# All of x ahead of the first weights in a state-space layer with a quantised feed-forward, with a new order on every engine

## What was changed

In the list of loads unit 0 stands behind all four chunks of x. On TensorE the four chunks are transposed one after another, with fewer matmuls of ones, and the first unit is multiplied with the high parts of all four before the low parts. ScalarE squares all four chunks ahead of the first split, but makes the first half of a constant table (`mv_rows(0)`) behind the first square; VectorE norms all four chunks ahead of the first low part; GpSimd makes the rows of a constant (`unit_rows`) first of all and takes the four reciprocal roots ahead of the first split. From there on, the same calls stand in a new order on all four compute engines to the end of the program; about 1,300 changed lines of the diff are such moves, of which a few are shown. No call is new, none is gone, save 50 matmuls of ones (98 before, 48 after).

```diff
 # SP, loads
             load_x(1)
-            load_unit(0)
             load_x(2)
             load_x(3)
+            load_unit(0)
             load_unit(1)
 # TensorE
             norm_rows()
-            keep_going(banks[3], 16)
+            keep_going(banks[3], 14)
             x_channels(0)
-            keep_going(banks[3], 6)
+            keep_going(banks[3], 5)
             x_channels(1)
-            keep_going(banks[3], 30)
+            x_channels(2)
+            keep_going(banks[3], 5)
+            x_channels(3)
             first_hi(0)
             first_hi(1)
-            keep_going(banks[3], 14)
+            first_hi(2)
+            first_hi(3)
             first_lo(0)
             first_lo(1)
-            x_channels(2)
-            first_hi(2)
             first_lo(2)
-            x_channels(3)
-            keep_going(banks[3], 8)
-            first_hi(3)
             first_lo(3)
             steps(0)
             steps(1)
-            item(0, 2)
             steps(2)
             steps(3)
+            item(0, 2)
             item(0, 3)
...
             hid_tokens(0, 2)
+            scores(0)
             item(1, 2)
             item(1, 3)
             hid_tokens(0, 4)
-            scores(0)
 # ScalarE
             square_x(0)
+            mv_rows(0)
             square_x(1)
-            h_hi(0)
-            h_hi(1)
-            split_unit(0)
             square_x(2)
             square_x(3)
+            h_hi(0)
+            split_unit(0)
+            h_hi(1)
             h_hi(2)
+            h_hi(3)
             split_unit(1)
             w_dt_hi()
-            h_hi(3)
-            mv_rows(0)
+            split_unit(2)
+            decay_rates()
             tap(0, "h0")
-            split_unit(2)
 # VectorE
             x_normed(0)
             x_normed(1)
+            mean_square_x(2)
+            mean_square_x(3)
+            x_normed(2)
+            own_doubled()
+            x_normed(3)
             h_lo(0)
-            mean_square_x(2)
             h_lo(1)
-            mean_square_x(3)
-            own_doubled()
-            x_normed(2)
             h_lo(2)
-            x_normed(3)
             h_lo(3)
 # GpSimd
+            unit_rows()
             rows_above()
             x_rstd(0)
             x_rstd(1)
-            triangle()
-            split_unit(0)
             x_rstd(2)
             x_rstd(3)
-            triangles_bf16()
+            split_unit(0)
+            split_unit(1)
             w_dt_lo()
-            split_unit(1)
             split_unit(2)
```

More of the change, by code:

```diff
@@ L941, in _ @@
             item(1, 8)
+            hid_tokens(1, 0)
             item(1, 9)
+            item(1, 10)
+            y_diag(0, 0)
             y_past(0, 1)
-            item(1, 10)
-            hid_tokens(1, 0)
+            item(1, 11)
             hid_tokens(1, 1)
-            y_diag(0, 0)
-            item(1, 11)
             item(2, 0)
-            hid_tokens(1, 2)
             item(2, 1)
             y_channels(0, 0)
+            hid_tokens(1, 2)
+            scores(1)
             item(2, 2)
+            decay_logs(1, 0)
+            hid_tokens(1, 4)
             y_diag(0, 1)
-            decay_logs(1, 0)
-            scores(1)
             item(2, 3)
-            hid_tokens(1, 4)
-            hid_tokens(1, 5)
             item(2, 4)
-            decay_logs(1, 1)
             project_out(0, 0)
             y_channels(0, 1)
+            decay_logs(1, 1)
             project_out(0, 1)
+            item(2, 5)
             decay_logs(1, 2)
+            hid_tokens(1, 5)
+            item(2, 6)
+            hid_tokens(1, 6)
+            hid_tokens(1, 3)
+            y_past(1, 0)
             decay_logs(1, 3)
-            item(2, 5)
-            item(2, 6)
+            item(2, 7)
             project_out(0, 2)
-            item(2, 7)
-            y_past(1, 0)
-            hid_tokens(1, 6)
             item(2, 8)
-            hid_tokens(1, 3)
+            item(2, 9)
+            item(2, 10)
+            y_diag(1, 0)
             hid_tokens(1, 7)
-            item(2, 9)
+            hid_tokens(2, 0)
             project_out(0, 3)
-            item(2, 10)
-            hid_tokens(2, 0)
-            y_diag(1, 0)
             item(2, 11)
@@ L992, in _ @@
             decay_logs(2, 0)
+            decay_logs(2, 1)
             hid_tokens(2, 4)
+            item(3, 5)
             hid_tokens(2, 5)
-            item(3, 5)
+            decay_logs(2, 2)
             y_diag(1, 1)
-            decay_logs(2, 1)
-            decay_logs(2, 2)
             item(3, 6)
@@ L1055, in _ @@
             item(g5, 1)
-            y_diag(3, 1)
+            y_channels(3, 0)
+            scores(4)
             y_past(3, 1)
-            scores(4)
-            y_channels(3, 0)
             item(g5, 2)
+            decay_logs(4, 0)
             hid_tokens(4, 4)
-            decay_logs(4, 0)
             item(g5, 3)
             y_channels(3, 1)
+            item(g5, 4)
+            project_out(3, 0)
+            hid_tokens(4, 5)
             decay_logs(4, 1)
-            item(g5, 4)
-            hid_tokens(4, 5)
             decay_logs(4, 2)
-            project_out(3, 0)
+            item(g5, 5)
+            project_out(3, 1)
             hid_tokens(4, 3)
-            project_out(3, 1)
-            item(g5, 5)
+            decay_logs(4, 3)
             item(g5, 6)
-            decay_logs(4, 3)
+            hid_tokens(4, 6)
             item(g5, 7)
@@ L1081, in _ @@
             item(g5, 10)
-            hid_tokens(4, 7)
             hid_tokens(g5, 0)
             y_past(4, 0)
+            hid_tokens(4, 7)
+            item(g5, 11)
             y_diag(4, 0)
+            item(g6, 0)
             hid_tokens(g5, 1)
-            item(g5, 11)
-            item(g6, 0)
+            y_past(4, 1)
+            hid_tokens(g5, 2)
             item(g6, 1)
-            hid_tokens(g5, 2)
-            y_past(4, 1)
             item(g6, 2)
+            hid_tokens(g5, 4)
+            scores(g5)
             decay_logs(g5, 0)
+            y_diag(4, 1)
             y_channels(4, 0)
-            y_diag(4, 1)
-            scores(g5)
-            hid_tokens(g5, 4)
             item(g6, 3)
@@ L1506, in _ @@
             hi("p", 1, 0)
+            hi("p", 1, 1)
+            tap(0, "h6")
             silu(0, "B")
-            tap(0, "h6")
-            hi("p", 1, 1)
+            silu(0, "C")
             hi("p", 1, 3)
             tap(0, "h7")
-            silu(0, "C")
+            hi("p", 1, 2)
             weights()
-            hi("p", 1, 2)
+            silu(0, "h4")
+            split_bc(0)
+            silu_gate(0, 1)
+            tap(1, "h0")
             hi("p", 1, 4)
-            silu_gate(0, 1)
@@ L1531, in _ @@
             tap(1, "h3")
+            x2_hi(0, 3)
+            hi("p", 1, 8)
+            x2_hi(0, 4)
+            tap(1, "B")
             silu(1, "h1")
[L1533 to L1536, removed]
             silu(1, "h2")
             silu(1, "h3")
+            decays(0, 0)
             tap(1, "C")
-            decays(0, 0)
+            own_hi(0, 0)
+            hi("p", 1, 7)
             decays(0, 1)
+            hi("p", 2, 0)
@@ L1542, in _ @@
+            tap(1, "h4")
+            decays(0, 2)
             m_hi(0, 0)
-            x2_hi(0, 4)
-            hi("p", 1, 8)
-            tap(1, "h4")
-            m_hi(0, 1)
[L1547 to L1552, removed]
+            tap(1, "h5")
+            hi("p", 2, 1)
+            decays(0, 3)
+            hi("o", 0, 1)
+            x2_hi(0, 5)
+            m_hi(0, 1)
             silu(1, "B")
-            silu(1, "C")
@@ L1598, in _ @@
-            x2_hi(1, 3)
-            scale_part(0)
-            decays(1, 2)
-            x2_hi(1, 4)
-            m_hi(1, 1)
+            x2_hi(1, 3)
+            scale_part(1)
+            hi("o", 0, 3)
+            widen_pick(0)
+            x2_hi(1, 4)
+            decays(1, 2)
+            tap(2, "h4")
+            own_hi(1, 0)
+            zero_terms_hi()
+            m_hi(1, 1)
+            hi("p", 2, 5)
+            decays(1, 3)
+            tap(2, "h5")
+            silu(2, "h1")
             hi("p", 2, 8)
+            silu_gate(2, 0)
@@ L1635, in _ @@
+            tap(3, "h0")
+            x2_hi(2, 0)
+            hi("p", 3, 3)
+            hi("p", 3, 2)
+            m_hi(1, 2)
+            ffn_hi(1)
+            tap(3, "h1")
+            hi("o", 1, 0)
+            x2_hi(2, 1)
+            x2_hi(2, 2)
+            tap(3, "h2")
+            y_hi(1, 0)
             hi("p", 3, 4)
-            x2_hi(2, 1)
+            past_scores_hi(2)
+            silu(2, "h7")
+            tap(3, "h3")
             m_hi(1, 3)
-            tap(3, "h2")
-            silu(2, "h7")
@@ L1640, in _ @@
-            y_hi(1, 0)
-            past_scores_hi(2)
             hi("p", 3, 6)
-            tap(3, "h3")
-            hi("o", 1, 2)
             tap(3, "B")
             silu(3, "h0")
+            hi("o", 1, 2)
             tap(3, "C")
-            x2_hi(2, 2)
             decays(2, 0)
+            m_hi(2, 0)
```

(202 more changed lines are left out.)

877 lines of the change are left out of this document (402 added, 475 removed).

## The program it belongs to

```python
h = x * rsqrt(mean(x * x, -1) + EPS) * norm_w
proj = einsum('bsd,od->bso', h, in_proj_w)          # gate, hBC, dt
hBC = silu(causal_conv(hBC, conv_w, conv_b))        # heads' inputs, B, C
dt = softplus(dt + dt_bias)
y = scan in chunks of 128 (M @ hid_dt inside a chunk, C @ state from the chunks before) + D_res
y = group_rms_norm(y * silu(gate)) * gnorm_w
x = layernorm(x + (x + y @ out_proj_w.T))
x = layernorm(x + (silu(x @ gate_w) * (x @ up_w)) @ down_w)   # weights dequantised from int32
```

## The kernel as it stood

| what | before |
|---|---|
| time, three runs | median 450.11 us (449.35 to 506.19) |
| profiled execution | 449.27 us, span 447.3 us |
| granted TensorE clock | 0.994 to 0.998 on the eight cores |
| busy share: PE, DVE, ACT, POOL | 97%, 82%, 83%, 85% |
| chain that ended last | PE 81%, POOL 5%, DVE 5%, issue 4%, ACT 2%, DMA 1% |
| PE waits of 24 to 300 us | 0.9, 0.7 and 0.3 us, one of each |
| mean of the split of a unit | ACT L1232 1.05 us, POOL L2826 2.14 us |
| slices of 11 us, DMA | 202, 230, 188, 164 GB/s in the first four |

### Its profile

The page is one execution under the profiler, slowest core; times in us unless marked ns, Lnnn a source line. Parts: engine busy times, 40 slices in busy tenths (PEclk is TensorE's granted clock), DMA queues, the critical chain, the costliest instruction groups (busy, mean ns, idle before and its releaser), DMA issues.

```text
span 447.3 us, 9136 instructions; the slowest of 8 cores (446.0 to 447.3 us)
## 1 busy us (share of the span) xinstructions
PE 432.6 (97%) x3163; PEld 251.8 (56%) x3163; DVE 365.1 (82%) x626; ACT 372.8 (83%) x600; POOL 378.5 (85%) x285
## 2 busy tenths in 40 slices
PE   8899999999999999999999999999999999899994
PEld 7854554455555555555555555555555555557683
DVE  3479987889879986997879768985988999987773
ACT  3699999899898899899998999989889899835340
POOL 4658858897999979999999999998999999994450
PEclk9999999999999999999999999999999999999999
DMA  8766853762629318646444675454545354138100
GB/s 202 230 188 164 197 189 103 236 205 78 210 99 297 117 55 252 220 118 213 145 141 113 192 236 189 154 190 134 197 143 171 121 172 147 51 107 317 48 16 24
DMA packets 24382, 71.35 MB, mean 160 GB/s; under 512 B 6020, under 2 KB 7086, under 8 KB 24338
## 3 DMA queue, kind: packets, MB, share of 16 engines
q1 hardware_dynamic: 24338, 70.78, 50.6%
HBM read 70.09 MB, written 0.67 MB: 158 GB/s over the span
## 4 chain that ended last, share of the span: by engine, by line
PE 81%; POOL 5%; DVE 5%; issue 4%; ACT 2%; DMA 1%; POOLq 0%; DVEq 0%; SPq 0%; ACTq 0%
PE bank L492 22%; PE bank L494 22%; PE bank L493 22%; PE bank L644 5%; POOL wr L2826 2%; PE bank L488 1%; DVE hid L1997 1%; POOL x L2842 1%; PE bank L693 1%; PE bank L619 1%; PE bank L772 1%; POOL hid L2913 1%; DVE btmp L1997 1%; DMA nw<-norm_w 1%; POOL x2f L2913 1%
## 5 line engine op out<-in xcount | busy, mean ns | idle before, releaser
L2826 POOL TENSOR_TENSOR wr<-wst,wr 128x1024 bf16<-128x1024 f32 x104 | 220.5, 2137 | 19.3 <-ACT wr L1232 19.3
L1997 DVE SCALAR_TENSOR_TENSOR hid<-bank,cparam,hid 128x511 f32<-128x511 f32 (+2 forms) x192 | 141.3, 744 | 30.8 <-ACT hid L1261 28.3
L1232 ACT ACTIVATE wr<-wst 128x1024 bf16<-128x1024 f32 x104 | 107.8, 1051 | 4.1 <-PE bank L494 4.1
L492 PE MATMUL bank<-hT,wr 128*128 128x512 bf16 (+1 forms) x304 | 108.9, 363 | 0.4 <-DVE hid L1997 0.3
L493 PE MATMUL bank<-hT,wr 128*128 128x512 bf16 (+1 forms) x304 | 109.0, 362 | 0.0
L494 PE MATMUL bank<-hT,wr 128*128 128x512 bf16 (+1 forms) x304 | 108.9, 362 | 0.0
L2842 POOL TENSOR_TENSOR x<-x2f,x 128x512 bf16<-128x512 f32 x48 | 58.5, 1222 | 7.6 <-ACT x L1333 7.5
L1261 ACT ACTIVATE hid<-bank,cparam 128x512 f32<-128x512 f32 x64 | 49.5, 774 | 11.4 <-PE bank L494 10.4
L494 PEld LDWEIGHTS bank<-hT,wr 128*128 128x128 bf16 x304 | 29.7, 98 | 32.1
L492 PEld LDWEIGHTS bank<-hT,wr 128*128 128x128 bf16 x304 | 29.7, 98 | 32.0 <-DVE hid L1997 2.3
L493 PEld LDWEIGHTS bank<-hT,wr 128*128 128x128 bf16 x304 | 29.8, 98 | 29.2
(11 more groups left out here) (294 smaller groups left out, 958.2 us busy)
## 6 DMA issues: line engine op xcount, KB each, us to landing
wst<-w_in SPq DMA_DIRECT2D x72, 512.0 KB, 4.3
wst<-w_out SPq DMA_DIRECT2D x32, 512.0 KB, 4.4
fst<-wgu SPq DMA_DIRECT2D x8, 512.0 KB, 6.7
wst<-wgu SPq DMA_DIRECT2D x6, 512.0 KB, 4.1
fw<-sgu SPq DMA_DIRECT2D x4, 512.0 KB, 8.2
wst<-wdn SPq DMA_DIRECT2D x4, 512.0 KB, 6.1
fst<-wdn SPq DMA_DIRECT2D x3, 512.0 KB, 3.5
hid<-x SPq DMA_DIRECT2D x4, 256.0 KB, 5.1
```

The costliest lines, as they stand in the source:

```text
L492: pe.matmul(out_ap, a_hi, b_hi, start=first, stop=False)
L1232: act.activation(wr[:, 0, n % RS, :], wst[:, r % RW, :], ACT.Copy).then_inc(S["act_Wh"], 1)
L1997: dve.scalar_tensor_tensor(out=o, in0=src, scalar=cparam[:, g, i, 3 - d:4 - d], in1=o, op0=ALU.mult, op1=ALU.add).then_inc(S[("dve_tap1", ...
L2826: pool.tensor_tensor(wr[:, 1, n % RS, :], wst[:, RAW_AT["unit", n] % RW, :], wr[:, 0, n % RS, :], ALU.subtract).then_inc(S["pool_Wl"], 1)
```

## On the chip

The edit saved 0.6% of the run time.

| | before | after |
|---|---|---|
| time, median | 449.78 us (four runs, lowest 449.35) | 446.92 us (446.70 to 447.20, four runs) |
| ratio to before | 1 | 0.994, 95% interval 0.9926 to 0.9954 |
| profiled execution | 449.27 us, span 447.3 us | 447.10 us, span 445.2 us |
| granted TensorE clock, mean of a core | 0.994 to 0.998 | 0.988 to 0.997 |
| first unit's last product ends, mean of cores (slowest) | 21.67 us (22.19) | 19.80 us (20.50) |

What follows compares the result with a forecast made beforehand. The prediction took TensorE to bound the kernel, busy 99.88 of 100 us in the middle. From 450.1 us it took 2.3 for the start and 0.2 for the orders behind it, giving 447.6 us, range 444.6 to 450.6.

Steps and rivals of the forecast that it cites:

- TensorE bounds the kernel, so an earlier start moves the end one for one.: Behind the first item's last products TensorE runs back to back, so the end moves with that point, 2.3 us earlier.
- The table half holds ScalarE and with it the last chunk.: In the start, the 1.90 us table half waits for GpSimd's constants, ends near 8.8 us; three squares end near 11.1.
- The sum for the first unit's last product: 19.8 us.: In the start, waits up to the last chunk's transposes near 14.4 us, then 5.4 us of products: 2.3 us before 22.1.
- GpSimd's constants were put at 6.9 us: In the start, constants ending at 5.76 us before get three selects of 0.87 us with their memset in front.
- The doubling of the own chunk: In the start, VectorE's doubling takes 1.12 us, between the third and fourth chunks' norms of 0.74 us each.
- the fourth chunk's norm, put at 13.9 us: In the start, fourth root near 11.9 us, then VectorE's two norms and one doubling end by about 13.9 us.
- 12 times 0.45: First unit on TensorE: sixteen high and eight low products for each of four chunks take 5.4 us.
- In the middle there are only about 2 us to win; a further 0.2.: Behind the start, new orders can add or remove waits; about 2 us are winnable, and 0.2 us gain is counted.
- The strongest way to slower, late entries in the new order.: Late entries ahead of TensorE's work make each group wait 1 to 1.5 us: 459 us or more; slower by over 2%: 0.04.

## Looking back

### Why the prediction came out right, and where its steps did not

The forecast was 447.6 us in a range of 444.6 to 450.6, as a change within 2%; measured were 446.92 us after 449.78, ratio 0.994 (0.9926 to 0.9954). Without its one run of 506.19 us the kernel before has a median of 449.45 us, so the time fell by 2.5 us, and the forecast said 2.5. The two parts of that sum were 2.3 us in the start and 0.2 behind it; the mean of the cores gives 1.87 and 0.53. That they add up to the same is luck.

**The main cause.** The gain comes from the first 22 us. Before, ScalarE and GpSimd split the first weight unit before they squared the third chunk of x and took its root, and VectorE normed the fourth chunk only after the third chunk's low part (on core 5 at 17.99 us, 2.6 us after its root). With all of x loaded first and normed first, TensorE's products of the first unit end 1.87 us earlier on the mean of the cores (21.67 to 19.80). With this start alone, behind it the old orders, the kernel took 447.36 us against 450.09 (ratio 0.9952); with everything else of the change and the old start it took 450.23 (0.9999). The start needs loads and orders together: the new load order alone gave 450.13 against 449.51 (1.001), the new orders with the old load order 449.22 (0.9977). Which engine's order does it is not separated, nor are the 50 matmuls of ones that the new start leaves out. An estimate from the rows of the kernel before bounds the ones: the third chunk's transposes began 0.06 to 0.53 us after its norm had ended, 0.3 on the mean of the cores, so fewer ones alone could not have brought them more than that earlier.

**TensorE bounds the kernel, so an earlier start moves the end one for one.** Right: it is busy 99.86 of 100 us in the middle, as before, and with the start alone the middle stays at 366.9 us. It is not a law for any size: with the table half moved back behind the first unit's high part, the first products came a further 2.30 us earlier, and the time only about 1.0 us (ratio 0.9918, 0.9894 to 0.9941, which overlaps the changed kernel's), as the middle grew by 0.59 us.

**The table half holds ScalarE and with it the last chunk.** That it holds the start is right, and shown by that same run: the second square began at 7.98 us with it and, on its core 7, at 5.35 us without. But it holds the first chunk as well, and the work that hung on this one ended last. VectorE took the second chunk's mean square before the first chunk's norm, so the first chunk came to TensorE at 9.61 us, after 1.7 to 2.8 us of idle time, where it came at 7.5 to 8.1 us before the change. From 9.61 us on TensorE worked without a wait to the first unit's last product. It came to the fourth chunk at 13.17 to 13.41 us, when that chunk's norm had ended (13.08 to 13.11).

**The sum for the first unit's last product: 19.8 us.** The mean of the cores is 19.80 us, but by errors that cancel. GpSimd's constants were put at 6.9 us and were ready at 6.07: the rows put in front of them filled a time in which GpSimd waited for VectorE's fills, so they cost 0.3 us and not 1.1. Of these 0.8 us only 0.2 reached the third chunk's norm (near 11.3 us in the sum, 11.14 measured), since VectorE, at the norms of the first two chunks from 8.81 to 10.36 us, took the third chunk's mean square at 10.27 us though its square was there at 9.30; the sum had no such wait. The doubling of the own chunk was taken from the old row at 1.12 us and took 0.42, which is the other 0.7. So the fourth chunk's norm, put at 13.9 us, ended at 13.08. Missing on the other side was TensorE's pace. The sum gave a chunk's transposes 0.45 us and the products 12 times 0.45; on core 7, the slowest in time, the fourth chunk's transposes took 0.85 us and the first eight products 0.85, so the transposes ended at 14.45 us, which is the time forecast, and the products at 20.30 instead of 19.8. So two steps failed. The sum had no term for the pace of TensorE in the start, although the chain of waits of the kernel before shows both paces: 16 ones in 1.82 us ahead of 8 us (0.11 each), and 14 in 0.78 us behind 14 us (0.06 each, less than the 0.08 to 0.11 noted for them ahead of the forecast). And it followed the last chunk, while TensorE's own work from the first chunk on ended last.

**"In the middle there are only about 2 us to win; a further 0.2."** The net is small, but as the sum of two larger terms: the tail lost 1.00 us (of it 0.8 a pair of waits for VectorE at the rows that scale the feed-forward's weights, which is gone) and the middle gained 0.47 us. The orders behind the start taken alone are worth nothing that was measured (0.9999, 0.9981 to 1.0017).

**The strongest way to slower, late entries in the new order.** It did not happen: GpSimd is busy 93.54 of 100 us in the middle after and 92.18 before, and the one wait of TensorE for GpSimd that the kernel before has in the middle, 0.7 us, is gone.

What stays open: which entries of the new middle cost the 0.5 us (0.9 with the old start). TensorE's waits there that the profile names add up to less than before (0.8 and 0.6 us against 0.9, 0.7 and 0.3). Open too is which of the start's moves on the four engines carry its gain.

### What to carry to other kernels

Where engines work off fixed lists, look in the first microseconds for what each list puts in front of the one input that the bound engine lacks; moving a load earlier gave nothing here until the lists behind it were moved too (1.001 alone, 0.9977 for the lists alone, 0.994 together). Then add up what the bound engine does from its first input on, and not only when the last input comes: here its own work from the first chunk on ended last. An entry that "fills a wait" is free only if its own input is there: a table of 1.9 us put behind the first square waited for another engine and cost 2.3 us of the start. When most of a diff is reordering, time the start and the rest apart, since the rest may be two terms of about the same size and opposite sign (here 1.0 us less and 0.5 to 0.9 more).

### What the runs showed of the hardware that was not expected

TensorE starts at the lower of its two paces and the profile's clock column does not show it: on core 7 of the changed kernel it reads 1.00 from the first microsecond on, while five ones take 0.53 us (0.106 each, the 1.2 GHz level) at 13 us and eight products 0.45 us (0.056 each, the 2.4 GHz level) at 16 us. The column read 0.50 on cores whose clock had been up and fell again: on core 2 of the changed kernel, where 14 ones took 0.95 us, a wait of 2.78 us followed, and the column reads 0.50 from 9 to 12 us. The Trainium skill, "TensorE: Matmul & The Clock Gate", section "Wait — 56ns, not 53.3ns?", gives 106.7 and 55.6 ns between matmuls of 128 columns at the two levels; the trace agrees on both.

When the pace rises differs by core and run: in the changed kernel at about 13 us on core 5 and 15.5 us on core 7, and as both had the same work without a wait from 9.61 us on, this alone puts their first products at 19.16 and 20.30 us. With 30 matmuls of ones in place of 14 ahead of the first chunk, four cores came to 19.15 to 19.17 us, three to 19.69 to 20.00 and one to 21.56 us. The pace was up on all eight by 9.61 us; the clock then fell on the four with 1.88 to 2.00 us of idle time ahead of the first chunk and stayed up on the four with 0.02 to 1.78 us.

VectorE's doubling of a 128x512 f32 chunk in SBUF took 1.12 us where a split of GpSimd (2.13 us) was running when it began, and 0.42 us where none was: 1.12 to 1.14 in the three kernels with the old orders at the start, ending 0.28 to 0.29 us behind the end of the split, and 0.42 in all five with the new ones. The norm beside it, which reads one operand from PSUM, took 0.75 us with a split of GpSimd beside it (the fourth chunk's, from 12.33 us in the changed kernel, the split from 12.38) and 0.74 without one (the fourth chunk's before, from 17.99 us). The Trainium skill, "SBUF — State Buffer", section "SBUF: two separate sides", says that certain VectorE operations and GpSimd take one pair of ports from each other for a whole instruction; these numbers agree with that.

The same load lands up to 2.6 us apart on the eight cores: in the changed kernel with unit 0 loaded ahead of the third chunk again, that chunk was there by 8.8 us on one core and at 11.4 us on another.
